# A selective-scan block on eight cores: two wait conditions of VectorE replaced, and a sum of squares moved to another PSUM bank

**Profile.** How to read it: one execution, slowest core, us unless ns; L and a number is a source line. 1 busy time by engine, 2 the same in 40 slices (tenths; PEclk the granted TensorE clock), 3 DMA queues, 4 the chain that set the end, 5 groups by cost and what they waited for, 6 DMA issues and landing times.

```text
span 8880.6 us, 107251 instructions; the slowest of 8 cores (8816.5 to 8880.6 us)
## 1 busy us (share of the span) xinstructions
PE 5360.4 (60%) x22944; PEld 2320.3 (26%) x22944; DVE 4364.4 (49%) x11279; ACT 1899.5 (21%) x3892; POOL 60.0 (1%) x117
## 2 busy tenths in 40 slices
PE   0058988634445445344454453444498999898888
PEld 0023333212222122122221221222233333333333
DVE  2046566465464564654655646546412121446564
ACT  0024333211211212112112121121121212223232
POOL 2000000000000000000000000000000000000000
PEclk7589999855656557556566575565588777778999
DMA  9953434200101002002011020020144433343434
GB/s 182 213 154 114 128 117 127 86 1 10 56 1 37 30 1 66 1 5 61 1 34 33 1 66 1 3 63 1 34 122 120 119 109 117 102 124 118 133 123 126
DMA packets 191432, 652.93 MB, mean 74 GB/s; under 512 B 21472, under 2 KB 46176, under 8 KB 179552
## 3 DMA queue, kind: packets, MB, share of 16 engines
q1 hardware_dynamic: 174672, 590.41, 21.4%
q0 software_dynamic: 16176, 55.66, 4.1%
HBM read 629.56 MB, written 72.09 MB: 79 GB/s over the span
## 4 chain that ended last, share of the span: by engine, by line
PE 46%; DVE 29%; issue 13%; DMA 7%; ACT 3%; DVEq 2%; ACTq 0%; SPq 0%; POOL 0%; POOLq 0%
PE ps L252 45%; DVE arena L588 4%; DVE arena L583 4%; DVE arena L784 4%; DVE hstate L1047 3%; DVE arena L592 3%; DVE arena L937 2%; DVEq L92 2%; DVE arena L1126 2%; DMA arena<-wffn 1%; DMA arena<-wm 1%; DVE arena L993 1%; DMA cffn<-arena 1%; PE p L259 1%; ACT arena L1111 1%
## 5 line engine op out<-in xcount | busy, mean ns | idle before, releaser
L252 PE MATMUL ps<-arena,wk 128*128 128x512 f16 x15552 | 3788.5, 406 | 1021.4 <-DMA wk<-cffn 479.7
L252 PEld LDWEIGHTS ps<-arena,wk 128*128 128x128 f16 x15552 | 1571.0, 103 | 3230.4 <-issue 2153.3
L252 PE MATMUL ps<-arena 128*64 128x128 f16 (+1 forms) x1568 | 475.7, 303 | 1287.3 <-DVE arena L937 1226.4
L1063 ACT ACTIVATE arena<-arena 128x128 f32<-128x128 f32 x1024 | 317.8, 310 | 2257.6 <-DVE arena L993 2257.6
L583 DVE SCALAR_TENSOR_TENSOR arena<-arena,prm,ps 128x512 f32<-128x512 f32 x512 | 382.3, 747 | 616.2 <-ACT arena L581 527.8
L252 PEld LDWEIGHTS ps<-arena 128*64 128x64 f16 (+1 forms) x1568 | 198.6, 127 | 1529.0 <-issue 1465.5
L993 DVE TENSOR_SCALAR arena<-ps,arena 128x128 f32<-128x128 f32 x1024 | 358.9, 350 | 293.6 <-PE ps L252 221.2
L1002 DVE TENSOR_TENSOR arena<-arena,ps 64x128 f16<-64x128 f16 x1024 | 286.0, 279 | 388.2 <-PE ps L252 267.2
L578 ACT ACTIVATE arena<-ps,prm 128x512 f32<-128x512 f32 x512 | 352.3, 688 | 526.2 <-DVE arena L588 509.7
L252 PE MATMUL ps<-arena,ones 128*128 128x128 f16 (+1 forms) x832 | 251.7, 345 | 267.6 <-ACT arena L1111 145.4
L588 DVE SCALAR_TENSOR_TENSOR arena<-arena,prm 128x512 f32<-128x512 f32 x512 | 384.4, 751 | 54.7 <-DVE arena L583 1.8
(11 more groups left out here) (123 smaller groups left out, 3873.2 us busy)
## 6 DMA issues: line engine op xcount, KB each, us to landing
wk<-cffn SPq DMA_DIRECT2D x512, 512.0 KB, 3.7
wk<-cm SPq DMA_DIRECT2D x256, 512.0 KB, 3.7
wk<-cip SPq DMA_DIRECT2D x136, 512.0 KB, 3.6
wk<-cop SPq DMA_DIRECT2D x64, 512.0 KB, 3.8
arena<-wffn POOLq DMA_DIRECT2D x16, 1024.0 KB, 14.4
cffn<-arena SPq DMA_DIRECT2D x16, 1024.0 KB, 9.6
arena<-wm POOLq DMA_DIRECT2D x16, 1024.0 KB, 12.0
cm<-arena SPq DMA_DIRECT2D x16, 1024.0 KB, 7.1
```

The costliest lines, as they stand in the source:

```text
L252: e.matmul(a, l, r, start=st, stop=sp, tile_position=tp),
L1063: sD[s] = B.E("s", lambda e, s=s: e.activation(Dex[s % 2], e1[s % 2], AF.Exp), waits=[(s_v, ve1[s])], inc=s_s)
```

**Old kernel.**

- Median of 5 runs: 8882.26 us (8830.84 to 9090.67)
- The profiled execution: 8882.26 us; span of its slowest core, core 7, 8880.6 us
- Spans of the cores: 8816.5 to 8880.6 us
- Busy over the span: PE 60%, PEld 26%, DVE 49%, ACT 21%
- Granted TensorE clock, mean of core 7: 0.699
- 1700 to 6200 us (most of the Mamba2 stage): DVE busy 2508.07 of 4500 us, PE 2065.57, ACT 828.98; granted clock 0.58
- Waits (L92) of VectorE's queue that the profile shows: 19736

**Task.**

```python
def step(h, inp):
    x_t, dt_t, B_t, C_t = inp
    dA = jnp.exp(dt_t * A)
    h = h * dA[:, :, None, None] + (dt_t[:, :, None] * x_t)[..., None] * B_t[:, None, None, :]
    y = jnp.einsum('bhpn,bn->bhp', h, C_t)
    return (h, y)
_, ys = jax.lax.scan(step, h0, (xsT, dtT, BT, CT))
y = jnp.moveaxis(ys, 0, 1) + xs * D[None, None, :, None]
y = y.reshape(Bt, L, D_INNER)
y = y * jax.nn.silu(z)
y = y * jax.lax.rsqrt(jnp.mean(jnp.square(y), axis=-1, keepdims=True) + EPS) * norm_w
return y @ out_proj_w.T
```

**Modification.** Before L1011 the two conditions (transpose of this pair done; second matmul of head `2p-3` done) become one, `tslot[s]`, which is the last matmul of TensorE's slot `s`. Before L1022 the condition that the state matmul of pair `p-2` is done is dropped. The sum of squares goes to bank 4 in place of bank 0.

```diff
                     if s % 2 == 0 and s < 32:
                         p = s // 2
-                        w0 = [(s_t, tTR[p]), (s_s, sv3)]
-                        if p >= 2:
-                            w0.append((s_t, tY[2 * p - 3]))
+                        w0 = [(s_t, tslot[s]), (s_s, sv3)]
                         for par in range(2):
                             vdx0 = B.E("v", lambda e, p=p, par=par: e.tensor_scalar(
                                 dxp[p % 2][:, par * 64:par * 64 + 64],
...
                         B.dr("v")
                         w0 = [(s_s, sv2)]
-                        if p >= 2:
-                            w0.append((s_t, tH[p - 2]))
                         for par in range(2):
                             vdxw0 = B.E("v", lambda e, p=p, par=par: e.tensor_scalar(
                                 dxw[p % 2][:, par * 64:par * 64 + 64],
...
-                    rmsm = t_mm(0, ps[0][:, 0:128], ones16[:, :], sqq[sl],
+                    rmsm = t_mm(4, ps[4][:, 0:128], ones16[:, :], sqq[sl],
                                 start=(c == 0), stop=(c == NC16 - 1),
                                 waits=[(s_s, sv)], inc=s_t)
                     rms_mm.append(rmsm)
                 rms_prev = rms_mm[-1]
-                sv = B.E("s", lambda e: e.activation(rstd2, ps[0][:, 0:128], AF.Ln,
+                sv = B.E("s", lambda e: e.activation(rstd2, ps[4][:, 0:128], AF.Ln,
                                                      scale=1.0 / DI, bias=epsb[:, 0:1]),
                          waits=[(s_t, rms_mm[-1])], inc=s_s)
                 B.dr("s")
                 sv = B.E("s", lambda e: e.activation(rstd2, rstd2, AF.Exp, scale=-0.5), inc=s_s)
-                guard(0, s_s, sv)
+                guard(4, s_s, sv)
```

**Outcome.** The edit saved 0.77% of the run time.

The kernel after took 8808.46 us (median of 28 runs; before 8891.78 us, median of 48). The ratio of after to before is 0.9923, 95% interval 0.9893 to 0.9953: 0.8% faster, or about 68 us of 8880. In part of the executions some cores run at a lower granted clock and take longer; the medians are over all executions, the ratio is over those without that. The profiled executions alone would hide most of it (spans 8880.6 and 8862.8 us), because the stages outside the scan vary by more than the effect from one execution to the next. So the scan is measured by itself here: from the start of the first L993 of a quarter to the end of its last state update, worked out from the starts in the trace and summed over the 32 quarters. It is 2692.8 us before and 2630.2 us after on core 7, and 2691.9 to 2694.0 against 2630.1 to 2631.4 us over the eight cores: 62 us less on every one.

A forecast was written before the change was run, and what follows sets the result against it. VectorE was taken to set the pace in the scan over heads. 448 waits x 0.12 = 54 us saved, less some 8 us absorbed by the handover, bank move zero, gave 8,836 us, range 8,800 to 8,876 us.

The forecast's parts named there:

- No data is waited for less: Waits before L1011 and L1022 in the scan: changed or dropped conditions were already met, so only wait instructions disappear.
- The two waits of a pair cost 0.12 us together: L1002 to L1022, pairs 2 to 15: 0.90 us with both waits, 0.78 without; 448 x 0.12 = 54 us.
- Everything passes through to the end: After L1022 only VectorE's own work and waits follow until L937, so the saved time should pass through.
- some 8 us: Taken off the 54 us for pairs of heads in which the handover absorbs part of the saving.
- the handover with TensorE: The one real handover in a pair of heads: L937 on VectorE, two matmuls on TensorE, then L1002.
- The other bank counts as zero: Sum of squares to bank 4: two waits leave its first matmul, two join the next quarter's first broadcast; zero.
- The way to the other side: Idle before L1002 jumps 0.43 to 0.89 us; a quarter more pairs at the long value adds 59 us: about 8,890.
- The chances: For the whole kernel's time: 0.50 faster, 0.45 the same, 0.05 slower.

**Why the prediction was right.**

The main cause: VectorE executes 896 wait instructions fewer, in a loop in which it is the engine that everything waits for, and each cost it 0.056 to 0.068 us although its condition had long been met. The scan takes 62 us less on every core (2692.8 to 2630.2 us on the one read closely), and the measured ratio of 0.9923 is 68 us. With the wait lists alone changed the ratio was 0.9921 and the scan took 2631.4 us; with as many waits put back, each a repetition of one that was already there, it took 2694.7 us.

- *No data is waited for less.* Right. A run with the new conditions and the old number of waits was as slow in the scan as the kernel before. Had the old conditions ever been late, part of the gain would have stayed.
- *The two waits of a pair cost 0.12 us together, read from the first two pairs of a quarter, which never had them.* Right: from the start of L1002 to that of L1022 the medians over 456 pairs fall by 0.042 + 0.005 + 0.077 = 0.124 us, and 448 x 0.124 = 56 us. The forecast had 54. The wait before L1011 gives less, as part of it passed while VectorE was still busy with L1002: with two waits the step from L1002 takes 0.205 us, no less than the step from L1002 to L1035 takes with one.
- *Everything passes through to the end, less some 8 us that the handover with TensorE absorbs.* The first half was right, the 8 us were wrong. Nothing was absorbed: the other nine steps of a pair kept their medians within 0.002 us, and four waits more cost their full 4 x 0.069 us. In place of 8 us lost, 6.5 us were gained in a way that the forecast did not have: VectorE is held up by about 0.35 us at every 128th instruction of its stream, where the delay shows at all, and in the 424 pairs read that had the two waits these hold-ups add up to 33.0 us before and 26.5 after. 56 + 6.5 = 62.5 us, against 62.6 measured.
- *The other bank counts as zero.* Right, and for the reason given: two of TensorE's waits moved from the first sum of squares, which comes about 0.2 us sooner, to the next quarter's first broadcast, which comes about 0.2 us later. With the bank alone changed the ratio was 1.0007 (0.9984 to 1.0029).
- *The way to the other side: an idle time before L1002 that jumps between 0.43 and 0.89 us and could shift to the long value.* It did not happen: the mean step from L993 to that instruction was 0.885 us before and 0.879 after. The 0.89 was also misread as a state of the handover. That L1002, at 3108.00 us of the trace before, is one of these 128th instructions; of the 456 steps only 5 before and 2 after were over 1.1 us, and each of them held such a place.

So the forecast had the cause right and the size a little small: 46 us where the scan gained 62 and the ratio gives 68, or 8814 us from the 8882 it started from. The two medians themselves, 8891.78 and 8808.46 us, are 83 us apart, and what exceeds 62 to 68 us of that is spread between executions. The chances fit less well. The interval of the ratio lies wholly below 1, and no change had 0.45; by a margin of 2% the two kernels would count as the same, and then the 0.50 for faster did not fit the forecast's own range, all of which lies within 1% of the old time. A pair of profiles can't show 62 us, as the stages outside the scan move by tens of us between executions (from the end of the scan to the end of the kernel, 2341 to 2536 us over the cores before and 2419 to 2515 after); the scan's own stretch can.

**What to carry to other kernels.**

In a loop bound by one engine, count its wait instructions and take out those that an earlier instruction of the same engine already implies. They are priced by the distance of their starts (0.069 us on VectorE here), not by their recorded 21 ns, and a place in the same kernel that lacks the wait shows the price before anything is changed. The same waits cost next to nothing where the engine idles for another engine anyway: 896 of them put there cost 8.6 us and not 62. Judge so small an effect by a stretch of the trace that holds it and little else.

**What the hardware showed that was not expected.**

VectorE starts late at every 128th instruction, waits counted. In 456 pairs of heads of the kernel before, 93 steps from one VectorE instruction to the next are over 0.2 us above their median, and each of the 93 holds an instruction with the same remainder when VectorE's instructions are counted by 128. So do all 67 such steps in the kernel after, all 89 with 896 waits put into the idle time, and all 84 with four waits more in a pair. Most of them are 0.35 us late. The four kernels come to such a place 142, 133, 142 and 150 times in those pairs. At the others less or nothing of the delay is seen: of the 17 steps of the kernel before that hold such a place and the wait for TensorE after L993, 5 were over 0.15 us late, and of the 24 in the step from L1022 to the next L993, 20 were.

That also says why the scan gained more than the price of the waits. In the pairs that had them, a pair is 40 VectorE instructions and the hold-ups add up to 33.0 us; the three other kernels with 40 (the bank alone moved, the waits put back, the waits in the idle time) have 32.9 to 33.0 us. With 38 instructions they are 26.5 us, with 39 they are 33.8, with 42 they are 30.9. Fewer places are passed with fewer instructions (134 with 40, 124 with 38), but the mean cost of one changes too (0.25 and 0.21 us), so the sum doesn't follow the number alone. (These sums count every such place in full, in the 424 pairs; the long starts of the table count only steps over 0.15 us, wherever they lie, in 456.)

A DMA queue goes with it; the queue, its packets, MB and share, before, after, and with four waits more, and TensorE's queue before:

```profile
q14 instruction: 331, 2.71, 0.1%
```

```profile
q14 instruction: 324, 2.65, 0.1%
```

```profile
q14 instruction: 338, 2.77, 0.1%
```

```profile
q8 instruction: 253, 4.15, 0.2%
```

331 - 324 = 7 packets for 896 instructions, and 338 - 324 = 14 for 1792: one packet of 2.71 MB / 331 = 8.2 KB for 128 instructions. The starts of the packets in the trace tie them to the places. Of 193 places in the Mamba2 stage of core 7 before, 164 are followed by a packet of this queue 0.5 to 0.8 us after the instruction there has started. But that is behind the late start, so the late start is not a wait for this packet; and at three quarters of the places the packet before it had ended 2.6 us earlier or more. What holds VectorE for the 0.35 us stays open.

The Trainium skill, page Runtime: NRT & Kernel Launch, section Instruction fetch mechanics, describes a refill of the instruction store in blocks, of 16 KiB and 256 instructions, whose crossing is mostly hidden. The trace agrees for TensorE: its queue moved 4.15 MB / 253 = 16.4 KB a packet, one for 256 of its 64,780 instructions. For VectorE the block is 128 instructions and 8.2 KB, and the crossing is not mostly hidden: 74 of the 142 were over 0.3 us late. There the measurement decides.
